# First attention by samples: token normalisation as ACT's scale and shift, and the values' padded copy moved to ACT

**Trace summary.** One profiled execution on the slowest core, in us unless ns is written; L12 is line 12 of the kernel. 1 busy time (PEld: TensorE's weight loads), 2 busy tenths in 40 slices (PEclk: granted clock), 3 DMA queues, 4 the chain that ended last, 5 costly groups with the idle time before them and its releaser, 6 DMA issues. The chain is left out here.

```text
span 1210.6 us, 21455 instructions
## 1 busy us (share of the span) xinstructions
PE 915.9 (76%) x7784; PEld 763.3 (63%) x7784; DVE 681.3 (56%) x1560; ACT 454.3 (38%) x847; POOL 415.9 (34%) x395
## 2 busy tenths in 40 slices
PE   0793388888875433999927999999999999907776
PEld 0452277677764332888716999898998999803343
DVE  3409588999874620212224566666666665537865
ACT  0223245455542251111113445445454554317621
POOL 2008444444432464700024344353444432110024
PEclk9976689999985555999965999999999999957767
DMA  9300000000004213545200000000000000000002
GB/s 186 106 1 0 1 2 2 0 0 0 0 1 148 84 38 104 188 153 176 89 19 10 1 11 4 7 10 0 8 0 8 5 1 1 1 0 1 1 24 51
DMA packets 33076, 43.54 MB, mean 36 GB/s; under 512 B 8944, under 2 KB 27394, under 8 KB 33028
## 3 DMA queue, kind: packets, MB, share of 16 engines
q1 hardware_dynamic: 23536, 33.67, 9.4%
q0 software_dynamic: 8256, 8.34, 2.7%
q10 hardware_dynamic: 1236, 0.91, 0.3%
HBM read 34.21 MB, written 9.04 MB: 36 GB/s over the span
## 5 line engine op out<-in xcount | busy, mean ns | idle before, releaser
L1556 DVE TENSOR_TENSOR ta_o_lo<-ps,ta_o_hi 128x552 fp32r<-128x552 f32 x128 | 93.7, 732 | 138.6 <-ACT ta_o_hi L1418 138.6
L1418 ACT ACTIVATE ta_o_hi<-ps 128x552 fp32r<-128x552 f32 x128 | 81.4, 636 | 211.3 <-PE ps L1347 211.3
L1364 PE MATMUL ps<-ta_o_hi,tied_w_hi 128*128 128x276 f32 x512 | 155.1, 303 | 0.4 <-DVE ta_o_lo L1556 0.4
L1366 PE MATMUL ps<-ta_o_hi,tied_w_lo 128*128 128x276 f32 x512 | 148.4, 290 | 0.0
L1365 PE MATMUL ps<-ta_o_lo,tied_w_hi 128*128 128x276 f32 x512 | 148.4, 290 | 0.0
L1682 POOL TENSOR_TENSOR ta_e<-ta_e,ta_rc 69x552 f32<-69x552 f32 x64 | 71.0, 1109 | 157.0 <-DVE ta_rc L1544 156.8
L706 POOL TENSOR_TENSOR at_e<-at_e,at_rc 69x552 f32<-69x552 f32 x64 | 69.5, 1106 | 96.3 <-DVE at_rc L656 96.3
L1364 PEld LDWEIGHTS ps<-ta_o_hi,tied_w_hi 128*128 128x128 f32 x512 | 96.8, 189 | 6.6 <-issue 6.1
L1365 PEld LDWEIGHTS ps<-ta_o_lo,tied_w_hi 128*128 128x128 f32 x512 | 97.1, 190 | 0.0
L1366 PEld LDWEIGHTS ps<-ta_o_hi,tied_w_lo 128*128 128x128 f32 x512 | 96.8, 189 | 0.0
L1345 PE MATMUL ps<-ta_at_hi,ta_xhi 69*128 69x276 f32 x256 | 78.3, 306 | 6.7 <-DVE ta_at_lo L1549 3.8
(11 more groups left out here) (248 smaller groups left out, 2178.5 us busy)
## 6 DMA issues: line engine op xcount, KB each, us to landing
w<-in_L_ffn_W SPq DMA_DIRECT2D x16, 1024.0 KB, 8.0
ex_tied_w<-in_L_attn_weight POOLq DMA_DIRECT2D x4, 1024.0 KB, 9.3
img_hi<-in_x SPq DMA_DIRECT2D x4, 576.0 KB, 11.7
expert_rows<-zero SPq DMA_DIRECT2D x4, 552.0 KB
ex_x<-expert_rows SPq DMA_DIRECT2D x8, 276.0 KB
expert_outputs<-ex_y SPq DMA_DIRECT2D x8, 276.0 KB
img_lo<-in_x SPq DMA_DIRECT2D x2, 576.0 KB, 18.4
out<-H SPq DMA_DIRECT2D x8, 144.0 KB
```

The source lines that it names most:

```text
L1364: pe.matmul(o, w_hi, o_hi, start=(g == 0 and t == 0), stop=False)
L1366: x = pe.matmul(o, w_lo, o_hi, start=False, stop=(g == 3 and t == 7))
L1418: return act.activation(dst, src, ACT.Copy)
L1556: dve.tensor_tensor(r(ol), vb[:, :, 0:CW].rearrange("p j (h t) -> p j h t", h=4), r(oh), ALU.subtract).then_inc(s_ol, 1)
```

**Timings so far.**

| what | before |
|---|---|
| time, median of 3 | 1214.62 us (1214.08 to 1217.72) |
| the profiled execution's own time | 1212.33 us |
| its span | 1210.6 us |
| PE busy in the span | 915.9 us (76%) |
| DVE busy | 681.3 us (56%) |
| ACT busy | 454.3 us (38%) |
| POOL busy | 415.9 us (34%) |
| first and last start of the padded copy L660 | 144.2 and 348.6 us |

**Task.**

```python
def _layernorm(x, axis=-1, eps=1e-05):
    m = jnp.mean(x, axis=axis, keepdims=True)
    v = jnp.var(x, axis=axis, keepdims=True)
    return (x - m) / jnp.sqrt(v + eps)
...
h = _L0_tok_ref(x, ...)                     # patches to tokens
h = jnp.concatenate([h, txt], axis=1)       # 32 x 69 x 256
h = h + _L0_attn_ref(_layernorm(h, axis=-1), L0_attn_w_qkv, L0_attn_w_proj, L0_attn_b_proj)
h = h + _L0_ffn_ref(_layernorm(h, axis=-1), ...)    # experts
h = h + _L1_attn_ref(_layernorm(h, axis=-1), ...)
h = h + _L1_ffn_ref(_layernorm(h, axis=-1), ...)
...
def _L0_attn_ref(x, w_qkv, w_proj, b_proj):
    # 16 heads of 16 channels
    qkv = jnp.einsum('bnc,cd->bnd', x, w_qkv)
    qkv = qkv.reshape(B, N, 3, HEADS, HEAD_DIM).transpose(2, 0, 3, 1, 4)
    q, k, v = (qkv[0], qkv[1], qkv[2])
    attn = jax.nn.softmax(jnp.einsum('bhqd,bhkd->bhqk', q, k) * SCALE, axis=-1)
    out = jnp.einsum('bhqk,bhkd->bhqd', attn, v)
    out = out.transpose(0, 2, 1, 3).reshape(B, N, C)
    return jnp.einsum('bnc,cd->bnd', out, w_proj) + b_proj
```

**Modification.** DVE no longer writes the normalised tokens. It computes `nm = -mean * rstd` for the two samples, and ACT writes `x * rstd + nm` with one activation for each sample. The copy of the values into their padded place goes from DVE to ACT as well. In ACT's order of a pair the copy comes before `out_heads(i, q, 0)` and the normalisation behind it, ahead of `turned(i, q, 1, 0)`; before the loop ACT normalises both first pairs and then drains the first bank.

```diff
+        nm = two("at_nm", [NT, 2])
...
+            def norm_x(i, q):
+                act.wait_ge(s_nm, i * 2 + (q + 1))
+                for j in range(2):
+                    x = act.activation(hn[q][:, j, :], k.sample(sample(i, q, j)), ACT.Identity,
+                                       bias=nm[q][:, j:j + 1], scale=rs[q][:, j:j + 1])
+                x.then_inc(s_hn, 1)
+
+            def v_pad(q, u):
+                b = filled(act, u)
+                copy(k.vp[q][:, :, :, 0:HD].rearrange("p j h e -> p (j h) e"),
+                     b[0:NT, :].rearrange("p (g e) -> p g e", e=HD)).then_inc(s_drained[u[0]], 1)
...
                 if prev:
                     with_bias(pT[bq], use(i, q, PROJ))
+                if nxt:
+                    v_pad(nq, use(i, q, V))
                 out_heads(i, q, 0)
+                if two_on:
+                    norm_x(i + 1, q)
                 turned(i, q, 1, 0)
...
             for q in range(2):
+                norm_x(0, q)
+            for q in range(2):
                 to_sb(hT[q], FIRST[HT, q])
                 to_sb(qT[q], FIRST[Q, q])
                 to_sb(kT[q], FIRST[K, q])
+                if q == 0:
+                    v_pad(0, FIRST[V, 0])
...
-            def ln_apply(i, q):
+            def ln_shift(i, q):
                 dve.wait_ge(s_rs, i * 2 + (q + 1))
-                for j in range(2):
-                    x = dve.tensor_scalar(hn[q][:, j, :], k.sample(sample(i, q, j)), mv[q][:, j, 0:1],
-                                          rs[q][:, j:j + 1], ALU.subtract, ALU.mult)
-                x.then_inc(s_hn, 1)
+                dve.scalar_tensor_tensor(nm[q][:], mv[q][:, :, 0], -1.0, rs[q][:], ALU.mult, ALU.mult).then_inc(s_nm, 1)
...
-            def v_pad(q, u):
-                b = filled(dve, u)
-                dve.tensor_copy(k.vp[q][:, :, :, 0:HD].rearrange("p j h e -> p (j h) e"),
-                                b[0:NT, :].rearrange("p (g e) -> p g e", e=HD)).then_inc(s_drained[u[0]], 1)
...
                 sums(i, q, 1)
-                if nxt:
-                    v_pad(nq, use(i, q, V))
                 if two_on:
-                    ln_apply(i + 1, q)
+                    ln_shift(i + 1, q)
...
             for q in range(2):
                 ln_stats(0, q)
-                ln_apply(0, q)
-            v_pad(0, FIRST[V, 0])
+                ln_shift(0, q)
```

More of the change, by code:

```diff
@@ L360, in attention @@
         s_par = sem("s_at_parity")
-        s_st, s_mv, s_ve, s_rs, s_hn = (sem(f"s_at_{n}") for n in ("stats", "meanvar", "vareps", "rstd", "hn"))
+        s_st, s_mv, s_ve, s_rs, s_nm, s_hn = (
+            sem(f"s_at_{n}") for n in ("stats", "meanvar", "vareps", "rstd", "nm", "hn"))
         s_full = [sem(f"s_at_bank_full{i}") for i in range(2)]
```

**Estimate beforehand.** The prediction took DVE to set the pace, with TensorE's 11.9 us per pair as the floor. From 1214.6 us it took off 18 for the pairs and added 2 at the start: about 1199 us, range 1191 to 1208 us.

**After the run.** The kernel now needs 1.1% less time.

| what | before | after |
|---|---|---|
| time, median of 4 runs each | 1214.88 us (1214.08 to 1217.72) | 1201.61 us (1197.59 to 1202.48) |
| ratio, 95% interval | | 0.9885 (0.9868 to 0.9901) |
| span of the profiled execution | 1210.6 us | 1200.1 us |
| one pair in the middle of the loop (mean of 12) | 13.67 us | 12.65 us |
| from the stage's first DVE operation to its last transposes by TensorE | 240.4 us | 227.4 us |

The kernel became 13.3 us faster. The stage of the diff alone gives 13.0 us of it in the two traces. Both of its ends are start times in the timeline: the parity sum, DVE's first operation of the stage (134.49 and 135.58 us), and the last step in which TensorE turns a projection back into the layout of the tokens (374.86 and 362.97 us). "One pair" is the distance from one such step to the next, L506 before and L508 after.

The account below looks back on a forecast made before the run.

Parts of the forecast that it names:

- DVE sets the pace.: Three pairs where the change acts: 13.7 us each, DVE busy 12.4 us of each, PE 11.9 us, ACT only 7.1 us.
- 1.2 us for each of 15 pairs, 18 us: In the pair loop, copy and normalisation leave DVE, row maxima come about 1.1 us earlier; counted gain 18 us.
- waits on ACT and POOL that stay: In the pair loop, these should hold about a third of the at most 1.8 us a pair can gain.
- An estimated 2 us once: At the stage's start, ACT's first drain stands behind the second pair's normalisation; with POOL's power and two activations, 2 us lost.
- ACT's load: Per pair, ACT's busy time rises by perhaps 1.5 us to 8.6 us, still with room.
- The strongest way to slower: In-order ACT holds turned weights and weighted values behind the normalisation; TensorE loses 0.5 us per pair, 1222 us; slower: chance 0.03.

**Why the prediction was right, and where its terms were off.**

**The main cause.** The change made the kernel faster by 13.3 us (1214.9 to 1201.6 us, ratio 0.9885) because each pair of samples in the first attention takes 12.65 us instead of 13.67. What shrank is DVE's line of steps from a pair's second row sums of the softmax to the next row maxima, 4.20 to 3.08 us. In that line stood the copy of the values, the normalisation and the addition of the projection. The addition has to wait until TensorE has turned the projection back into the layout of the tokens, and TensorE could do this only after the copy had drained the PSUM bank that both use. TensorE's work stayed at 11.9 us per pair; its idle time fell from 1.8 to 0.7 us.

**It takes both moves.** With the copy alone on ACT a pair gained 0.28 us, with the normalisation alone it lost 0.05 us; together they gained 1.02 us. With the copy alone, the normalisation on DVE starts earlier, beside POOL's scaling of the weights, and takes 1.70 us instead of 1.39. With the normalisation alone, TensorE still waits 0.78 us for the copy before it turns the projection back, and DVE's addition can come only behind that. When the small shift was also put ahead of the row sums, so that ACT got it early, the normalisation alone gained 0.09 us per pair and the time was that of before, 1214.0 us; DVE then stood idle for 0.92 us before the addition. No run gave DVE's normalisation another place, away from POOL's scaling, so what the copy alone could bring in another order is not shown.

**It is not DVE's load as such.** With the change made and a useless row sum of 0.67 us put back on DVE, about as long as the copy, a pair took 12.74 us, 0.09 us more. At the rate of the gain, 1.02 us for operations of 1.61 us taken off DVE, it should have cost 0.4 us. That kernel kept DVE busy 11.5 us per pair; with the normalisation alone moved and the shift put early, DVE was busy only 11.3 us, and a pair took 13.58 us.

**"DVE sets the pace."** The prediction began with DVE busy 12.4 of 13.7 us per pair. That was near the truth but told too little: DVE's line counted for its order, not for its sum. The copy alone left DVE busy 12.14 us per pair, the normalisation alone 12.13 us, and the pairs took 13.40 and 13.72 us.

**"1.2 us for each of 15 pairs, 18 us."** The mechanism was right: TensorE's step behind the copy, which turns the projection back, no longer waits 0.8 us, and the row maxima come 1.1 us earlier behind the row sums, as the prediction had worked out from the timeline (it had TensorE's step start 0.75 us earlier, where its own times of the copy, 253.05 and 253.70 us, give 0.65; the trace shows 0.84, counted from the row sums). The size was off: of TensorE's 1.8 idle us per pair it left a third, 0.6 us, in waits, a share taken from no row; 0.7 us stayed. In the loop a pair gained 1.02 us, 12.3 us over 12 pairs; the last ones, partly at the lower clock and with no tokens left to normalise, gained 1.3 us, and the first ones, from the first row maxima to the first turned-back projection, 2.1 us. Together that is 15.7 us, not 18. The 2.1 us came with a mean granted clock of 0.93 instead of 0.87; with ACT's first drain put ahead of its second normalisation, the same stretch ran at 0.87 and gained 0.8 us, so some 1.2 us of it are probably the clock's. The prediction named waits on ACT and POOL that stay; TensorE's four main waits of before, together 1.7 us per pair, went, and a new one came, which it had not named: TensorE waits 0.46 us per pair for the normalised tokens, because DVE's shift comes late. But that wait is not what the forecast lacked: with the shift moved ahead of the row sums it vanished, and a pair still took 12.62 us, because the waits for POOL's scaled weights and ACT's evictions took its place. With TensorE busy for 94% of a pair little is left for any single wait to give.

**"An estimated 2 us once" at the start.** The prediction put it down to ACT's first drain of a bank, which stands behind the second pair's normalisation. That drain came 1.8 us later; at the first row maxima the loss was 2.7 us (10.55 to 13.22 us behind the stage's first DVE operation), on a stretch with a mean granted clock of 0.57 instead of 0.65. The step named was the right one: with the first drain put ahead of the second normalisation on ACT, the row maxima began at 11.05 us. But most of that was given back further on, and that kernel took 1200.1 us, not distinguishable from 1201.6.

**ACT's load.** Forecast at 8.6 us per pair, it was 8.5 us; the normalisation took 0.59 us for one sample, the copy 0.59 us. The Trainium skill, "ScalarE: Activation LUTs", section "What ACT_TABLE_LOAD costs", gives an activation 186 ns, 0.833 ns for each element and about 93 ns for each operand that is a pointer per partition; for 256 elements with scale and bias an estimate by that page is 0.585 us, and the trace agrees with 0.588 us.

**The strongest way to slower** was that ACT would hold back the turned weights behind the normalisation. The prediction priced it at 0.5 us per pair and 1222 us. The wait exists: with the normalisation alone on ACT, the shift came late, ACT stood waiting 1.79 us for it with the turned weights behind it in its order, and TensorE waited 0.86 us per pair for the tokens. That kernel took 1223.2 us, but not by this price: a pair was only 0.05 us longer than before, and in its profiled run most of the excess lay at the stage's start and in two pairs at a lower granted clock. In the change itself the copy's move makes the shift come earlier (ACT waits 0.48 us), and the mechanism costs little. Why the granted clock fell to 0.50, TensorE's lower level, in the profiled run of the slower kernel stays open.

**What to carry to other kernels.**

When two steps of a busy engine stand in one line before a third that waits for another engine, moving one of them may bring nothing: follow the line to the point where the next engine takes over, and ask after each move what the third step will then wait for. Here the line became 1.12 us shorter for operations of 1.6 us taken off, and the pair 1.02 us; the copy alone gave 0.27 us in the line and 0.28 us in the pair; the normalisation alone gave 0.30 us in the line and nothing in the pair, so a shorter line must also be followed to what the other engines then wait for. In the engine that takes the work over, the order of its steps matters as much as its free time: a step put ahead of an eviction holds the eviction back for as long as its own input is late.

**What the runs showed of the hardware.**

Two kinds of DVE operation were stretched by an operation of POOL (GpSimd) beside them. The shift of two numbers per partition took 0.16 us where POOL was idle, 0.45 us in the changed kernel, where it ended at 249.83 us as the first of POOL's two scalings ended (the pair of them starts at 248.71 us, 1.1 us each), and 0.94 us with the normalisation alone moved (from 263.18 us to the end of POOL's scaling at 264.10). Put ahead of the row sums it took 0.16 us in all pairs. The two normalising operations on DVE took 0.73 us with POOL idle, 1.39 us in the loop before, and 1.70 us with the copy moved away. The row sums, and the copy that reads PSUM, kept their 0.67 us beside POOL, and the same normalisation on ACT took 0.59 us per sample everywhere.

The Trainium skill, "SBUF — State Buffer", section "Who interferes with whom", says that DVE and GpSimd share a pair of SBUF ports, that the one that comes first keeps it for its whole instruction, and that it concerns DVE instructions with two SBUF inputs or in a two-port mode (such as `tensor_scalar`), and on trn2 never `tensor_reduce`. The traces agree, with the 0.94 us shift, the 1.70 us normalisation and the 0.67 us of the row sum that was put back on DVE.
